# Causal mask of three pairs: small matmuls on the scores in place of a select on the weights

**Trace summary.** The page is one execution under the profiler, slowest core; times in us unless marked ns, Lnnn a source line. Parts: engine busy times, 40 slices in busy tenths (PEclk is TensorE's granted clock), DMA queues, the critical chain, the costliest instruction groups (busy, mean ns, idle before and its releaser), DMA issues.

```text
span 2725.2 us, 54321 instructions; the slowest of 8 cores (2710.6 to 2725.2 us)
## 1 busy us (share of the span) xinstructions
PE 2263.2 (83%) x21482; PEld 1365.2 (50%) x21482; DVE 1238.2 (45%) x2585; ACT 1481.8 (54%) x1917; POOL 533.8 (20%) x552
## 2 busy tenths in 40 slices
PE   4787889889999974789998999898997888887773
PEld 2355456556666642455554646455564444444431
DVE  3166665555554445333222232323222466665655
ACT  2232223222223221258888888787887777786640
POOL 0000000000000000000010000000002577676676
PEclk9999899999999986799999999999998899998895
DMA  8034443212111112400000000000003112121221
GB/s 285 31 92 95 102 92 86 70 59 66 55 55 40 40 39 85 109 19 8 17 15 13 21 7 17 10 19 7 8 6 107 69 71 81 53 83 49 86 79 47
DMA packets 62295, 156.09 MB, mean 57 GB/s; under 512 B 7969, under 2 KB 24353, under 8 KB 61538
## 3 DMA queue, kind: packets, MB, share of 16 engines
q1 hardware_dynamic: 59184, 143.68, 15.9%
q0 software_dynamic: 1024, 8.39, 2.4%
q10 hardware_dynamic: 1842, 0.54, 0.1%
HBM read 110.64 MB, written 58.72 MB: 62 GB/s over the span
## 4 chain that ended last, share of the span: by engine, by line
PE 62%; DVE 14%; POOL 8%; issue 6%; ACT 5%; DMA 3%; ACTq 0%; SPq 0%; POOLq 0%; DVEq 0%
PE F L1021 10%; PE SB L1072 10%; PE AVB L1090 8%; PE AV L970 7%; PE SA L951 7%; PE F L1049 5%; DVE bnst L1138 3%; POOL ff L818 3%; PE F L927 3%; PE F L1061 3%; ACT attB L1615 3%; PE F L913 2%; POOL ytB L824 2%; POOL xtB L827 2%; PE F L871 1%
## 5 line engine op out<-in xcount | busy, mean ns | idle before, releaser
L1615 ACT ACTIVATE attB<-SB,negCB 128x1024 bf16<-128x1024 f32 (+3 forms) x1152 | 1154.5, 1045 | 274.8 <-PE SB L1072 268.7
L1090 PEld LDWEIGHTS AVB<-VB,attB 128*128 128x128 bf16 x8448 | 385.7, 99 | 258.0 <-issue 136.5
L1090 PE MATMUL AVB<-VB,attB 128*128 128x65 bf16 x8448 | 459.9, 196 | 48.3 <-POOL attB L803 36.4
L1072 PE MATMUL SB<-Q,K 64*128 64x512 bf16 (+3 forms) x2304 | 440.5, 378 | 58.9 <-ACT attB L1615 58.1
L1574 ACT ACTIVATE attA<-SA,cst 128x256 bf16<-128x256 f32 x272 | 125.0, 467 | 341.6 <-PE SA L951 338.1
L803 POOL TENSOR_SCALAR_AFFINE_SELECT attB<-attB 128x256 bf16<-128x256 bf16 x256 | 106.1, 418 | 983.6 <-ACT attB L1615 983.4
L1021 PE MATMUL F<-BT,wrB 128*128 128x512 bf16 x1024 | 288.6, 384 | 10.9 <-DVE K L1364 6.8
L970 PE MATMUL AV<-Va,attA 128*128 128x512 bf16 x1056 | 285.1, 396 | 0.0
L951 PE MATMUL SA<-qbA,XT 128*128 128x256 bf16 (+1 forms) x2176 | 275.0, 271 | 4.9 <-ACT attA L1574 4.9
L1242 DVE TENSOR_TENSOR asum<-asum,attA 128x256 f32<-128x256 f32 (+1 forms) x256 | 106.7, 417 | 326.2 <-ACT attA L1574 323.1
L951 PEld LDWEIGHTS SA<-qbA,XT 128*128 128x128 bf16 x2176 | 210.1, 99 | 83.2 <-issue 10.2
(11 more groups left out here) (149 smaller groups left out, 2402.2 us busy)
## 6 DMA issues: line engine op xcount, KB each, us to landing
xp<-x SPq DMA_DIRECT2D x64, 512.0 KB, 6.0
xs<-xp SPq DMA_DIRECT2D x32, 512.0 KB, 3.2
xtB<-xs SPq DMA_DIRECT2D x32, 512.0 KB, 6.9
out<-xtB SPq DMA_DIRECT2D x32, 512.0 KB, 3.6
b_scr<-lntA SPq DMA_DIRECT2D x32, 256.0 KB, 2.8
K<-b_scr SPq DMA_DIRECT2D x32, 256.0 KB, 4.1
c_scr<-ctxT SPq DMA_DIRECT2D x64, 128.0 KB, 1.9
CTX<-c_scr SPq DMA_DIRECT2D x8, 1024.0 KB, 5.7
```

The source lines that it names most:

```text
L1072: mm = e.matmul(M.SB[g % 2][:, h, qo:512], M.K[64 * h:64 * h + 64, p % NR, kc * 128:(kc + 1) * 128], M.Q[64 * h:64 * h + 64, p % NR, q0 + ...
L1090: mm = e.matmul(M.AVB[:, h, 66 * t:66 * t + 65], M.attB[:, g % 3, h, t * 128:(t + 1) * 128], M.VB[:, p % NR, kc, h, 0:65], start=(n == 0 a ...
L1615: q.on(e.activation(M.attB[:, g % 3, :, qo:512], M.SB[g % 2][:, :, qo:512], AF.Exp, bias=M.negCB[:, 8 * p + i:8 * p + i + 1])).then_inc(P. ...
```

**Timings so far.**

| | before |
|---|---|
| time of 3 runs, median (lowest to highest) | 2737.04 us (2727.45 to 2989.66) |
| time of the profiled execution | 2726.74 us |
| its span, slowest core | 2725.2 us |
| spans of the 8 cores | 2710.6 to 2725.2 us |
| granted TensorE clock, mean of a core | 0.933 to 0.938 |
| busy: PE, ACT, DVE, POOL | 83%, 54%, 45%, 20% |

**Computes.**

```python
x = x + attn_a(layernorm(x)); x = x + ffn(layernorm(x))   # first layer, one wide head
x = x + attn_b(layernorm(x)); x = x + ffn(layernorm(x))   # second layer
# attn_b: S = 4096, 16 heads of 64
q, k, v = (einsum('bsd,hde->bhse', x, W) for W in (Wq, Wk, Wv))
scores = einsum('bhse,bhte->bhst', q, k)
scores = where(tril(ones((S, S))), scores / sqrt(64), -inf)
out = einsum('bhst,bhte->bhse', softmax(scores), v)
y = x + concat(out) @ Wo
y = (y - mean) * rsqrt(var + 1e-3) * gamma + beta
```

**Patch.** For the last 3 pairs (`p >= HEAD`, HEAD = 5) the select is gone. TensorE adds to the diagonal square of the scores a matrix that holds 0 where the query sees the key and -1e30 where it does not, by two accumulating matmuls for each head with 64 rows each; the exponential then gives zero there. The constants of these matmuls are made by VectorE and one GpSimd select at the start of the second layer. The values' matmul of these steps waits for the exponential instead of the select. The planner's estimates for a diagonal step change too: 0.42 us for its scores instead of 0.32, and no 0.7 us after its exponential. The first 5 pairs keep the select.

```diff
@@ -18,6 +18,7 @@
+HIDE = -1e30
@@ -388,14 +389,13 @@
 
     def score(self, g, dur):
         self.plan.append(("bS", g))
-        self.pe = max(self.pe, self.exp.get(g - 2, 0.0)) + 0.32
+        self.pe = max(self.pe, self.exp.get(g - 2, 0.0)) + (0.42 if STEPS[g][4] < 4 else 0.32)
         self.act = max(self.act, self.pe + 0.1) + dur
         self.exp[g] = self.act
 
-    def value(self, g, cost, masked, after):
+    def value(self, g, cost, after):
         self.plan.append(("bAV", g))
-        t = self.exp[g] + (0.7 if masked else 0.1)
-        self.pe = max(self.pe, t, after) + cost
+        self.pe = max(self.pe, self.exp[g] + 0.1, after) + cost
 
     def rest(self):
         while any(self.lanes):
@@ -486,7 +486,7 @@
         share = st.left() * cost[g] / sum(cost[g:])
         st.fill(max(st.exp.get(g + 1, st.pe + 0.6) - av + 0.4, st.pe + share),
                 0.3 if n >= cnt - 2 else 1.5)
-        st.value(g, av, n < 4, fin if n == 0 else 0.0)
+        st.value(g, av, fin if n == 0 else 0.0)
         if n == cnt - 1:
             st.put(("bfin", x))
             fin = st.dve + 0.12
@@ -791,13 +791,16 @@
             barrier(q, tb, P)
         elif kind == "bconsts":
             q.wait_ge(P.d_bconst, 1)
+            q.wait_ge(P.d_tri, 1)
+            q.on(e.affine_select(out=M.tri, in_=M.tri, compare_op=ALU.is_ge, fill=HIDE, base=0,
+                                 pattern=[[1, 128]], channel_multiplier=-1)).then_inc(P.g_tri, 1)
             q.on(e.affine_select(out=M.sel8, in_=M.sel8, compare_op=ALU.not_equal, fill=1.01,
                                  base=0, pattern=[[-16, 8]], channel_multiplier=1)
                  ).then_inc(P.g_bconst, 1)
         elif kind == "bS":
             g = a[0]
             j = STEPS[g][4]
-            if j < 4:
+            if j < 4 and g < FIRST[HEAD * NQ2]:
                 at = M.attB[:, g % 3, :, 128 * j:128 * j + 128]
                 q.wait_ge(P.a_bexp, g + 1)
                 q.on(e.affine_select(out=at, in_=at, compare_op=ALU.is_ge, fill=0.0, base=0,
@@ -1072,12 +1075,22 @@
                 mm = e.matmul(M.SB[g % 2][:, h, qo:512],
                               M.K[64 * h:64 * h + 64, p % NR, kc * 128:(kc + 1) * 128],
                               M.Q[64 * h:64 * h + 64, p % NR, q0 + qo:q0 + 512], start=True,
-                              stop=True, tile_position=(64 * h, 0))
+                              stop=(n >= 4 or p < HEAD), tile_position=(64 * h, 0),
+                              skip_group_check=True)
+            if n < 4 and p >= HEAD:
+                q.wait_ge(P.d_tri, 2)
+                for k in range(2):
+                    for h in range(2):
+                        mm = e.matmul(M.SB[g % 2][:, h, qo:qo + 64 * (k + 1)],
+                                      M.half[64 * h:64 * h + 64, k, :],
+                                      M.hide[64 * h:64 * h + 64, k, 0:64 * (k + 1)], start=False,
+                                      stop=(k == 1), tile_position=(64 * h, 0),
+                                      skip_group_check=True)
             mm.then_inc(P.p_bs, 1)
         elif kind == "bAV":
             g = a[0]
             x, p, i, kc, n, cnt = STEPS[g]
-            if n < 4:
+            if n < 4 and p < HEAD:
                 q.wait_ge(P.g_bmask, masked(g))
             else:
                 q.wait_ge(P.a_bexp, g + 1)
@@ -1344,11 +1357,25 @@
             barrier(q, tb, P)
         elif kind == "bconsts":
             q.on(e.memset(M.sel8, 0.0)).then_inc(P.d_bconst, 1)
+            q.on(e.memset(M.tri, 0.0)).then_inc(P.d_tri, 1)
             q.on(e.memset(M.sel32, 0.0)).then_inc(P.d_z, 1)
             q.wait_ge(P.d_z, 1)
             q.on(e.memset(M.sel32[0:64, 0:16], 1.0))
             q.on(e.memset(M.sel32[64:128, 16:32], 1.0)).then_inc(P.d_bconst, 1)
             q.on(e.memset(M.VB[:, :, :, :, 64:66], 1.0)).then_inc(P.d_bconst, 1)
+            q.on(e.memset(M.half, 0.0))
+            q.on(e.memset(M.hide[0:64, 1, 0:64], HIDE))
+            q.on(e.memset(M.hide[64:128, 0, 64:128], 0.0)).then_inc(P.d_z, 1)
+            q.wait_ge(P.d_z, 2)
+            q.on(e.tensor_copy(M.half[0:64, 0, 0:64], M.ident[0:64, 0:64]))
+            q.on(e.tensor_copy(M.half[0:64, 1, 64:128], M.ident[0:64, 0:64]))
+            q.on(e.tensor_copy(M.half[64:128, 0, 0:64], M.ident[64:128, 64:128]))
+            q.on(e.tensor_copy(M.half[64:128, 1, 64:128], M.ident[64:128, 64:128]))
+            q.wait_ge(P.g_tri, 1)
+            q.on(e.tensor_copy(M.hide[0:64, 0, :], M.tri[0:64, :]))
+            q.on(e.tensor_copy(M.hide[0:64, 1, 64:128], M.tri[0:64, 0:64]))
+            q.on(e.tensor_copy(M.hide[64:128, 0, 0:64], M.tri[64:128, 64:128]))
+            q.on(e.tensor_copy(M.hide[64:128, 1, :], M.tri[64:128, :])).then_inc(P.d_tri, 1)
         elif kind == "btr" and a[2] == 3 and not on_scalar(kind, *a):
             n, t = a[:2]
             bk, freed = in_bank(it[:-1])
@@ -1763,6 +1790,9 @@
         M.bt_in = M.K[:, NR - 1, :].rearrange("p (a b) -> p a b", a=4)
         M.ctxn = alloc(sb, "ctxn", [128, 2, 4, 128], BF16)
         M.ctxT = alloc(sb, "ctxT", [128, 2, 512], BF16)
+        M.half = alloc(sb, "halfB", [128, 2, 128], BF16)
+        M.hide = alloc(sb, "hideB", [128, 2, 128], BF16)
+        M.tri = M.ctxn[:, 0, 0, :]
         M.sel32 = alloc(sb, "sel32", [128, 32], BF16)
         M.sel8 = alloc(sb, "sel8", [128, 8], F32)
         M.csel = alloc(sb, "csel", [128, 32], BF16)
```

More of the change, by code:

```diff
@@ L1621 @@
 SEMS = ("d_const d_bn d_mv d_aff d_fprep d_gp d_cast d_evac d_sq d_cc d_neg d_asum d_rec d_x1 d_h "
-        "d_g d_bconst d_z d_bsq d_csel d_pm d_pq d_cv d_bneg d_bden d_brec d_ctxn d_yg "
+        "d_g d_bconst d_z d_tri d_bsq d_csel d_pm d_pq d_cv d_bneg d_bden d_brec d_ctxn d_yg "
         "a_cast a_evac a_ln a_rstd a_cln a_cc a_exp a_cvl a_cv a_bexp "
-        "g_const g_mask g_bconst g_bmask g_xb g_yg g_x3 g_h p_prod p_s p_av p_bs p_bav "
+        "g_const g_mask g_bconst g_tri g_bmask g_xb g_yg g_x3 g_h p_prod p_s p_av p_bs p_bav "
         "cst_in f_in wb_cast gb_in wo_in").split()
```

**Effect.** New time over old: 0.9896, so faster.

| | before | after |
|---|---|---|
| executions at the usual clock | 2727.45, 2737.04, 2726.68 us | 2702.45, 2703.39, 2700.39 us |
| ratio of these, 95% interval | | 0.9896, 0.9862 to 0.9931 |
| profiled execution: time, slowest span | 2726.74, 2725.2 us | 2702.45, 2700.9 us |
| mean span of the 8 cores | 2717.7 us | 2692.5 us |

The kernel became about 1% faster: 28 us by the ratio (19 to 38 by its interval), 25 us by the mean span.

A forecast was written before the change was run, and what follows sets the result against it. The prediction held that no engine is full and the order ties them together; -36 - 10 + 19 + 2 = -25 us, against undisturbed times of 2727 to 2737, gave 2706 us, range 2682 to 2732.

The forecast's parts named there:

- TensorE's waits for the select: Last three pairs, from about 2000 us: TensorE's idle time on selects, 36.4 us in 13 waits, goes, nearly all on the path.
- GpSimd's freed time: GpSimd loses 96 selects, about 39 us, and 143.6 us of mostly slack waits; 10 us gained by earlier feed-forward, shorter tail.
- The mask matmuls: Four small matmuls added in each of 96 steps: 0.2 us a step, 19 us in all, nearly all paid on TensorE.
- The constants: VectorE's making of the constants at the start of the second layer adds about 2 us.
- No sign for the reordering: The planner also reorders the filling work; the prediction gave that no sign of its own.

**Why the prediction was right in its total, and wrong in two of its terms.**

The main cause of the measured 1% is that values' matmuls and, behind them, exponentials no longer wait for a select in GpSimd's queue. I call "stage" the time from the start of the last cast of projected values to that of the last exponential, in which the last three pairs run, and "tail" the time from there to the end; both are means over the cores. With the planner's old estimates kept, and so the filling work in its old order, and the select replaced by mask matmuls, the stage shrank by 31.6 us, from 574.7 to 543.1 us, the tail stayed as it was, and the kernel took 2699.3 us. With the new estimates and so the new order, but the select kept, it took 2742 to 2749 us. In the changed kernel itself the stage is 531.2 us, and 32 of the 43.5 us that it lost lie in the 24 blocks of four diagonal steps, which take 5.13 us each in place of 6.47.

- **TensorE's waits for the select, 36 us, nearly all on the path: right in its mechanism, somewhat large.** The 13 waits on core 2 are gone, and ScalarE's idle time before the exponentials there fell from 268.7 to 226.8 us. In the new order, taking TensorE's wait away while GpSimd still ran a select that nobody waited for shortened the stage by 28.6 us. How much of this is the idle time and how much the lower clock behind it is not separated.
- **GpSimd's freed time, 10 us: the mechanism is right for the stage, 14.7 us there, and wrong for the tail.** With 96 selects whose output nobody reads put back behind ScalarE, the stage grew by 14.7 us and the span by 12.2 us, in one execution. Together the two terms are 43 us in the new order. In the old order they come, net of the mask matmuls, to 31.6 us, where the prediction counted 46 us gross. Their split in the old order was not measured. The shorter tail that was part of this term did not come: the tail was 99.6 us before, 99.7 with the old order and the mask matmuls, 115.7 after.
- **The mask matmuls, 19 us, nearly all paid: this step failed twice, in the size and in the path.** The size was taken from the 0.23 us for which a pair of 128-column score matmuls is on record, but matmuls overlap. On all eight cores the four mask matmuls of a step delay TensorE's next matmul by 0.085 us, not 0.2 (behind a 512-column score pair it starts after 0.41 us instead of 0.32): 8 us for 96 steps. And little of that is paid. Without all 384 the stage was no shorter (533.2 against 531.2 us), with 768 no longer (531.8 us); a diagonal block took 5.05, 5.13 and 5.21 us with none, one and two sets, 2 us for a set in 24 blocks. In the diagonal block shown in the traces, score pairs follow each other at 1.00 us with and without them, at ScalarE's pace, and then TensorE waits 0.71 us for VectorE's context in both kernels. And with them left out, the granted clock fell to 0.52 in the 3.5 us behind that block, where it was 1.00 with them, a pair of score matmuls took 0.61 us instead of 0.39, and the work there ended later. A mean of 97 to 101 us busy in 120 does not make an engine the limit of each step. That the two heads' matmuls share TensorE shows in the times at the higher clock: from a 128-column to a 512-column pair of score matmuls the start of what follows moves from 0.16 to 0.32 us, 0.42 ns for a column of both heads, and a third output projection matmul of 512 columns behind two moves it from 0.44 to 0.66 us, 0.43 ns for a column of that one alone. The 192 columns that the mask adds for each head come to 0.08 us at that rate, an estimate that the measured 0.085 us bears out. This agrees with the Trainium skill, TensorEngine Tiling (Array Packing), section "Key Properties": different tiles can execute matmuls in parallel.
- **The constants, 2 us:** the last cast of projected values starts at 2043.4 us on average before and at 2045.7 us after, while kernels with the same constants spread from 2043.0 to 2047.2 us. A price near 2 us fits and can't be told from that spread.
- **No sign for the reordering: nearly right for the total, but it hides a large exchange, and this is the second term that failed.** With the mask matmuls the new order makes the stage 11.9 us shorter and the tail 16.0 us longer, 2702.1 us in place of 2699.3. With the select it only makes the tail longer, and the kernel 17 us slower than before by the ratio of 1.0063.

So the total, -25 us forecast and 25 to 28 measured, is in part luck. In the changed kernel the stage got 43.5 us shorter and the tail 16 us longer, with about 2 us for the constants ahead of both. The forecast of 46 us of gain was near what the stage shows. The 16 us of longer tail were not in the sum, and 19 us for the mask matmuls were, of which next to nothing is seen: two errors of nearly the same size and of opposite sign.

**Where the rest of the gain went.** The stage is 43.5 us shorter and starts 2.3 us later, so attention ends 41.2 us sooner on average, the kernel 25.2 us. On core 2 the new order leaves GpSimd 76 us of work behind the attention instead of 67. With TensorE's last values moved ahead of the feed-forward pieces they used to wait for, the tail stayed at 117.0 us, so TensorE's order at this place is not what makes it long. That GpSimd's and VectorE's leftover pieces make it long is the reading that is left; it follows from the busy times and the chain of waits and was not tested by moving those pieces.

**What to carry to other kernels.**

A short piece of work on an engine with a long in-order queue costs its place in that queue: 0.41 us of select made TensorE wait 36 us in 13 places, and moving the work to the busiest engine cost next to nothing, since other engines set the pace at just that place. Price added work by how far it moves the start of the engine's next instruction, not by the length of its record, and then by whether the engine waits there anyway, not by its busy share. When a stage shrinks, look at what is still queued behind it, and try the change with the old order of work before crediting a new one.

**What the runs showed of the hardware.**

Added matmuls went with a higher clock: over 2045 to 2580 us the granted clock was 0.93 to 0.94 on the eight cores with no mask matmuls, 0.95 to 0.96 with one set and 0.96 to 0.97 with two, and the time of a 512-column output projection matmul on core 2 was 397, 389 and 388 ns on average. In the kernel before, at 0.89 to 0.90, it was 406 ns. These are four executions, one of each kernel. Whether the added matmuls alone raise the clock can't be told from them: with mask matmuls and the old order it was 0.93 to 0.95.

Small matmuls add less time than their records show: four of them with 64 rows, two of 64 columns and two of 128, stand in the trace with 0.26 us together, and delay the next matmul by 0.085 us at the higher clock.

In the kernel before the clock falls behind a wait for the select: in the 6 us that begin where the 2.49 us of idle time end the granted clock was 0.72, and 1.00 in the 5.5 us ahead of it. These two windows, of before (window, length, busy PE, PEld, DVE, ACT, POOL; granted clock, DMA share, GB/s):

```profile
2306.00:2311.50 5.50, 4.91 (x58) 2.56 (x54) 3.16 (x5) 5.36 (x7) 4.79 (x3) 1.00 0.51 197
...
2314.00:2320.00 6.00, 5.79 (x49) 3.05 (x49) 3.30 (x8) 3.50 (x4) 4.70 (x6) 0.72 0.14 50
```

So this wait of TensorE was paid twice, once as idle time and once at the lower clock behind it.
